# Value rows staged in a second place, first attention units split early, mask rows placed between the gathers

## What was changed

The value steps' pairs k = 2 to 5 (of 8) are staged in `M_TB` instead of `M_ST`, with a semaphore of their own; pairs 0, 1, 6 and 7 stay in `M_ST`. ScalarE does the splits of units 0 and 1 within the last value steps and runs one small exponential early; the projection functions are moved below the definition of `split` for that. TensorE waits for the copies of the first 14 value steps before unit 0's scores and for all 16 before unit 1's. VectorE does its splits 0 and 1 ahead of four waits. GpSimd waits for step 87 (before: 95) and writes both mask rows ahead of the gathers of sequence 1's keys.

```diff
--- before.py
+++ after.py
@@ -182,7 +182,7 @@
         pj_done, sq_ok, ms_ok, sc_ok = (sem(n) for n in ("pj_done", "sq_ok", "ms_ok", "sc_ok"))
         sd_ok, nw_ok, nf_ok, rs_ok = sem("sd_ok"), sem("nw_ok"), sem("nf_ok"), sem("rs_ok")
         ab_ok, rot_ok, rt_done, rt_cp, v_cp = (sem(n) for n in ("ab_ok", "rot_ok", "rt_done", "rt_cp", "v_cp"))
-        st_out = [sem("st_out0"), sem("st_out1")]
+        st_out, vt_out = [sem("st_out0"), sem("st_out1")], sem("vt_out")
         idx_ok, tr_in = sem("idx_ok"), sem("tr_in")
         k_in, v_in = [sem("k_in0"), sem("k_in1")], [sem("v_in0"), sem("v_in1")]
         q_in, vn_in = [sem("q_in0"), sem("q_in1")], [sem("vn_in0"), sem("vn_in1")]
@@ -207,6 +207,10 @@
         def slot_all(par, t=None):
             return v(M_ if t is None else t, par * SLOT, [512, 4], [1, 512])
 
+        def value_rows(c, q):
+            k = (c - 10) * 4 + q
+            return (M_TB + (k - 2) * 1024) if 2 <= k < 6 else (M_ST + (k % 2) * 1024)
+
         def next_slot(c):
 
             if isinstance(c, int) and c > 8:
@@ -375,8 +379,11 @@
                     dst = dap(knT, q * (8 * P * HK * S) + (c - 8) * 128, [[HK * S, P], [P * HK * S, 8], [1, 128]])
                 else:
                     dst = dap(qT, c * 128 + q * (8 * P * HQ * S), [[HQ * S, P], [P * HQ * S, 8], [1, 128]])
-                src = v(M_, M_ST + (q % 2) * 1024, *(([512, 2], [1, 512]) if late else ([128, 8], [1, 128])))
-                sp.dma_start(dst, src).then_inc(st_out[q % 2], 16)
+                if late:
+                    src = v(M_, value_rows(c, q), [512, 2], [1, 512])
+                else:
+                    src = v(M_, M_ST + (q % 2) * 1024, [128, 8], [1, 128])
+                sp.dma_start(dst, src).then_inc(vt_out if late and 2 <= (c - 10) * 4 + q < 6 else st_out[q % 2], 16)
 
             def chunk_moves(c, last, load, load_wo=None):
                 if last is not None:
@@ -421,7 +428,8 @@
 
 
             for par in range(2):
-                sp.wait_ge(st_out[par], 16 * NST // 4)
+                sp.wait_ge(st_out[par], 16 * (NROT // 4 + 2))
+            sp.wait_ge(vt_out, 64)
 
             def new_values(b, par):
                 t, o = VAL[par]
@@ -589,12 +597,12 @@
 
             gather_keys(0, 0, True)
             gather_values(0, 0, True)
-            gather_keys(1, 1, True)
-            pool.wait_ge(pj_done, NST)
+            pool.wait_ge(pj_done, NST - NT)
             mask_row(0, 0, True)
             mask_row(1, 1, True)
+            gather_keys(1, 1, True)
             for par in range(2):
-                pool.wait_ge(st_out[par], 16 * NST // 4)
+                pool.wait_ge(st_out[par], 16 * (NROT // 4 + 2))
             nc.gpsimd.memset(v(M_, VAL[1][1] + 4096, [1, 1024]), 0.0).then_inc(zero_ok, 1)
             gather_values(1, 1, True)
             with pool.Fori(1, B // 2) as i:
@@ -859,8 +867,6 @@
                 project_chunk(c, c % 2)
 
             pe.wait_ge(ab_ok, NROT)
-            pe.wait_ge(v_cp, NST - NROT)
-
             pe.wait_ge(rt_cp, NROT)
 
             def scores(i, u):
@@ -949,7 +955,9 @@
                     elif not known or i >= 1:
                         tails(i - 1, u + 16 - GU)
 
+            pe.wait_ge(v_cp, NST - NROT - 2)
             scores(0, 0)
+            pe.wait_ge(v_cp, NST - NROT)
             scores(0, 1)
             two_batches(0)
             with pe.Fori(1, B // 2 - 1) as i:
@@ -1200,25 +1208,25 @@
                     if not known or 0 <= s - 3 < NROT:
                         turned(s - 3, c if t >= 3 else c - 1, (t - 3) % NT)
                     if known and s >= NROT:
-                        stage_free(c, t)
-                        copy(wide(M_, M_ST + ((t // 2) % 2) * 1024 + (t % 2) * 512), bank(t % 4)).then_inc(v_cp, 1)
+                        k = (c - 10) * 4 + t // 2
+                        if t % 2 == 0 and k < 2:
+                            stage_free(c, t)
+                        elif t % 2 == 0 and k == 2:
+                            act.wait_ge(ab_ok, NROT)
+                        elif t % 2 == 0 and k >= 6:
+                            act.wait_ge(st_out[k % 2], 16 * (NROT // 4 + 1))
+                        copy(wide(M_, value_rows(c, t // 2) + (t % 2) * 512), bank(t % 4)).then_inc(v_cp, 1)
+                        if s == NROT + 3:
+                            nc.scalar.activation(stat[:, 49:50], cst[:, C_S:C_S + 1], ACT.Exp)
+                        if s == NST - 4:
+                            split(0, 0)
+                        if s == NST - 2:
+                            split(0, 1)
                     if t < 4 and not (known and c == NCH - 1):
                         chunk_job(next_slot(c)[0], 1 - par, t)
                     if t >= 4 and (not known or c < 8) and t % 2 == 0:
                         act.wait_ge(tp_done, c * 8 + (56 + t - 3))
                         copy(wide(A_, c * 2048 + (t - 4) * 512), bank(4)).then_inc(wj_act, 1)
...
 
             QIN = 16 * (2 + NPP - KG)
 
@@ -1237,6 +1245,18 @@
                     copy(rounded(M_QH + par * HQ * S + h * P, 2 * P), v(M_, M_QT + par * HQ * S + h * P, [1, 2 * P])).then_inc(qh_ok, 1)
                 copy(rounded_blocks(M_KS + (u % RING) * 2 * KEYS, ROUND),
                      v(A_, A_KT + par * KTB + h * S, [256, ROUND], [1, S])).then_inc(kh_ok, 1)
+
+            project_chunk(0, 0)
+            project_chunk(1, 1)
+            act.wait_ge(x1_out, 16)
+            for half in range(2):
+                act.wait_ge(kst_out[half], 64)
+            with act.Fori(1, 4) as i:
+                project_chunk(i * 2, 0)
+                project_chunk(i * 2 + 1, 1)
+            for c in range(8, NCH):
+                project_chunk(c, c % 2)
+
 
             def expo(i, u):
                 g = u % 2
@@ -1292,8 +1312,9 @@
                     if not known or i * 16 + u + RING < B * HK:
                         split(i, u + RING)
 
-            for u in range(RING):
+            for u in range(2, RING):
                 split(0, u)
+            act.wait_ge(vt_out, 64)
             expo(0, 0)
             two_batches(0)
             with act.Fori(1, B // 2 - 1) as i:
@@ -1697,11 +1718,6 @@
                 project_chunk(c, c % 2)
 
 
-            dve.wait_ge(rt_cp, NROT)
-            dve.wait_ge(v_cp, NST - NROT)
-            dve.wait_ge(wj_act, 64)
-            dve.wait_ge(tp_done, 128)
-
             def split(i, u):
 
                 par, h = (u // HK) % 2, u % HK
@@ -1744,8 +1760,13 @@
                     if not known or i * 16 + u + RING - 1 < B * HK:
                         split(i, u + RING - 1)
 
-            for u in range(RING - 1):
-                split(0, u)
+            split(0, 0)
+            split(0, 1)
+            dve.wait_ge(rt_cp, NROT)
+            dve.wait_ge(v_cp, NST - NROT)
+            dve.wait_ge(wj_act, 64)
+            dve.wait_ge(tp_done, 128)
+            split(0, 2)
             mask_min(0, 0)
             two_batches(0)
             with dve.Fori(1, B // 2 - 1) as i:
```

More of the change, by code:

```diff
@@ L1209, in project_chunk @@
                         copy(wide(A_, c * 2048 + (t - 4) * 512), bank(4)).then_inc(wj_act, 1)
[L1211 to L1220, removed]
             QIN = 16 * (2 + NPP - KG)
```

## The program it belongs to

```python
q = jnp.einsum('bsd,ed->bse', x, Wq).reshape(bsz, seqlen, HQ, D)
k = jnp.einsum('bsd,ed->bse', x, Wk).reshape(bsz, seqlen, HK, D)
v = jnp.einsum('bsd,ed->bse', x, Wv).reshape(bsz, seqlen, HK, D)
q = _rope(_rmsnorm(q, q_norm_w), pos)
k = _rope(_rmsnorm(k, k_norm_w), pos)
kc = k_cache[block_table].reshape(bsz, L, HK, D)
vc = v_cache[block_table].reshape(bsz, L, HK, D)
k_all = jnp.concatenate([kc, k], axis=1)
v_all = jnp.concatenate([vc, v], axis=1)
...
scores = jnp.einsum('bqhd,bkhd->bhqk', q, k_all) * SCALE
scores = jnp.where(valid[:, None, None, :], scores, -1e+30)
probs = jax.nn.softmax(scores, axis=-1)
o = jnp.einsum('bhqk,bkhd->bqhd', probs, v_all)
```

## The kernel as it stood

| | before |
|---|---|
| median of the timed runs | 1432.46 us |
| the profiled execution's own time | 1430.98 us |
| its span in the profile | 1429.1 us |
| PE busy (TensorE matmuls) | 1378.6 us (96%) |
| DVE busy (VectorE) | 937.5 us (66%) |
| ACT busy (ScalarE) | 940.2 us (66%) |
| POOL busy (GpSimd) | 594.0 us (42%) |
| mean DMA rate | 206 GB/s |
| share of PE in the chain that ended last | 89% |

### Profiler output for the unedited kernel

How to read it: one execution, slowest core, us unless ns; L and a number is a source line. 1 busy time by engine, 2 the same in 40 slices (tenths; PEclk the granted TensorE clock), 3 DMA queues, 4 the chain that set the end, 5 groups by cost and what they waited for, 6 DMA issues and landing times.

```text
span 1429.1 us, 31059 instructions
## 1 busy us (share of the span) xinstructions
PE 1378.6 (96%) x8757; PEld 1207.2 (84%) x8757; DVE 937.5 (66%) x2760; ACT 940.2 (66%) x2746; POOL 594.0 (42%) x680
## 2 busy tenths in 40 slices
PE   4999998999999997999999999999999999999999
PEld 3864556888888886899999999999999998888876
DVE  6426315777776760788888888888888885333344
ACT  3010115999999971898988898989888985333231
POOL 3100000333333357677777777777777740000000
PEclk8897999999999998999999999999999999999999
DMA  6700654555565449688888888888888894453301
GB/s 185 295 13 24 211 176 162 179 168 187 165 215 160 137 141 316 183 297 295 294 278 289 280 288 287 297 295 287 283 285 275 290 312 122 133 169 105 122 1 59
DMA packets 231144, 295.08 MB, mean 206 GB/s; under 512 B 29018, under 2 KB 167834, under 8 KB 231090
## 3 DMA queue, kind: packets, MB, share of 16 engines
q1 hardware_dynamic: 199890, 189.67, 40.6%
q0 software_dynamic: 31200, 104.73, 21.9%
HBM read 232.39 MB, written 61.95 MB: 206 GB/s over the span
## 4 chain that ended last, share of the span: by engine, by line
PE 89%; DVE 5%; ACT 2%; issue 2%; DMA 1%; SPq 1%; ACTq 0%; DVEq 0%
PE PS L613 74%; PE PS L610 15%; DVE R_ L1404 2%; ACT R_ L1086 1%; DMA scratch_vn<-M_ 1%; DVE A_ L1401 1%; DVE A_ L1404 1%; SPq L303 1%; DVE M_ L1407 1%; DVE A_ L1407 0%; DMA A_<-in_L_cond_log_dt 0%; ACT M_ L1086 0%; DMA scratch_knT<-M_ 0%; ACT A_ L1086 0%; DVE M_ L1404 0%
## 5 line engine op out<-in xcount | busy, mean ns | idle before, releaser
L613 PE MATMUL PS<-R_ 128*128 128x512 f32 (+4 forms) x2952 | 740.9, 394 | 19.2 <-DVE R_ L1404 10.4
L613 PEld LDWEIGHTS PS<-R_ 128*128 128x128 f32 (+3 forms) x2952 | 531.2, 190 | 113.1 <-issue 10.5
L1086 ACT ACTIVATE M_<-PS 128x512 f32<-128x512 f32 (+2 forms) x490 | 270.5, 554 | 148.5 <-PE PS L610 67.4
L610 PE MATMUL PS<-cst,M_ 128*128 128x128 f32 x1632 | 253.5, 278 | 9.6 <-DMA M_<-in_L_ffn_gate_w 2.4
L1404 DVE TENSOR_TENSOR R_<-A_,R_ 128x416 fp32r<-128x416 f32 (+2 forms) x312 | 210.4, 676 | 79.1 <-ACT R_ L1086 76.1
L565 POOL DMA_INDIRECT A_<-scratch_kT,idc x212 | 216.7, 1022 | 59.8 <-issue 55.6
L543 POOL TENSOR_TENSOR x1T<-x1T 128x512 f32<-128x512 f32 x80 | 103.2, 1289 | 330.5 <-DVE x1T L1404 330.4
L613 PE MATMUL PS<-M_ 128*128 128x128 f32 (+1 forms) x1408 | 227.2, 305 | 0.4 <-ACT M_ L1086 0.4
L1086 ACT ACTIVATE R_<-A_ 128x416 fp32r<-128x416 f32 (+2 forms) x312 | 183.6, 594 | 65.7 <-PE PS L613 60.3
L610 PEld LDWEIGHTS PS<-cst,M_ 128*128 128x128 f32 x1632 | 194.8, 143 | 21.7 <-issue 10.6
L613 PEld LDWEIGHTS PS<-M_ 128*128 128x128 f32 x1408 | 179.8, 192 | 29.1 <-issue 27.9
(11 more groups left out here) (107 smaller groups left out, 1091.0 us busy)
## 6 DMA issues: line engine op xcount, KB each, us to landing
A_<-scratch_kT SPq DMA_DIRECT2D x300, 128.0 KB
scratch_qT<-M_ SPq DMA_DIRECT2D x32, 512.0 KB, 3.0
M_<-scratch_qT SPq DMA_DIRECT2D x32, 512.0 KB
scratch_oT<-M_ SPq DMA_DIRECT2D x30, 512.0 KB
A_<-scratch_oT SPq DMA_DIRECT2D x8, 1920.0 KB, 10.6
A_<-scratch_kpad POOLq DMA_DIRECT2D x4, 2048.0 KB, 11.6
M_<-in_L_cond_k_cache SPq DMA_DIRECT2D x8, 1024.0 KB, 7.1
scratch_kT<-A_ SPq DMA_DIRECT2D x8, 1024.0 KB, 5.1
```

What stands on the lines that cost most here:

```text
L610: return nc.tensor.transpose(o, i, cst[0:rows, C_ID:C_ID + rows])
L613: return nc.tensor.matmul(o, l, r, start=start, stop=stop)
L1086: return nc.scalar.activation(o, i, ACT.Copy)
```

## Timing with the edit

New time over old: 0.9898, so faster.

The changed kernel takes 1418.56 us (median of 4 runs, 1417.91 to 1418.97) against 1432.66 us before (4 runs, 1432.23 to 1434.97). The ratio is 0.9898, with a 95% interval of 0.9881 to 0.9915, which is 12.2 to 17.0 us of saving. The forecast was 1421.4 us, between 1418.8 and 1426.5 us: right in direction and in most of its size, 2.8 us too high, and outside its range by 0.2 us.

The account below looks back on a forecast made before the run. TensorE was taken to set the end, its losses between projections and attention being lost outright. 8.4 + 2.2 + 2.0 - 1.0 = 11.6 us, taken as 11 us, gave 1421.4 us, between 1418.8 and 1426.5 us.

Parts of the forecast that it names:

- The idle time: TensorE before the last 48 value matmuls: places of their own for pairs 2 to 5 remove 8.36 us.
- its clock: Last 48 value matmuls, 13.19 us at clock 0.50: without the idle time about 2.2 us come back.
- The mask rows: GpSimd's mask rows, some 5 us, move to where they hold up no unit of the first sequence; no term.
- The hand-over by early splits and an early table load: From projections to unit 0's scores: scores follow the last projection at once, about 2 us more saved.
- The stall by late keys of sequence 1: Keys gathered some 5 us later, split wanted about 12 us earlier, DMA saturated: 1 us of stall deducted.
- The rest of the kernel: Everything outside the gap, its clock, the hand-over and the stall: the sum gives it no term.

Follow-up runs that it names:

- the second run: The full change once more, unchanged, on the chip of the run without the staging: 1415.90 us (6 runs) against 1430.32 us before, ratio 0.9912.

## Afterwards

### Why the forecast had the main mechanism right and the saving too small

The main cause of the saving: ScalarE no longer waits 17.96 us for a store of value rows, so TensorE no longer idles 8.36 us before the last 48 value matmuls, and mask rows written early let attention follow at once. In the traces the last value copy moved from 575.85 to 565.06 us and the first exponential from 580.14 to 567.78 us, 12.4 us; the spans differ by 12.3 us. With the staging alone undone the kernel took 1426.89 us against 1415.90 us for the full change and 1430.32 us before, on one chip. With only the staging kept it took 1429.63 us against 1433.03 us before: neither half brings the saving without the other.

**The idle time, said to be worth 8.36 us, and its clock, 2.2 us.** Right: 10.6 us were forecast for the two. The copy of the last value step came 10.79 us earlier, of which 0.12 us were there already at step 87, the last copy before the old gap. In the 5 us window after the old gap the granted clock was 0.50, the lower level of 1.2 GHz; in the changed kernel it is 1.00, and the value steps are one unbroken stretch. The Trainium skill's page "TensorE: Matmul & The Clock Gate" (Part 1: The HAM clock gate) says that activity releases the throttle and idleness brings it back; the trace agrees, with 8.36 us of idle time in front of the 0.50.

**The mask rows, said to move to where they hold up no unit.** Right, and worth more than the forecast let a reader see. It gave them no term of the sum, although without them the first terms can't be had: with the new staging alone the kernel took 1429.63 us against 1433.03 us, 3.4 us instead of 10.6 us, since the first mask operation waited for a row that was done at 576.25 us. With the rows moved too it took 1420.85 us.

**The hand-over by early splits and an early table load, said to bring 2.0 us.** About right: from the last value copy to the first exponential it took 4.29 us before and 2.72 us after, 1.6 us less. VectorE's mask operation sets what is left: it ended at 567.67 us, and the exponential started 0.11 us later, as it did when the kernel was run again. The trace puts the 0.94 us of waiting down to the store of staged value rows, and in the second run to VectorE.

**The stall by late keys of sequence 1, put at 1.0 us, with saturated DMA as its cause.** This step failed. DMA was as busy as feared (shares of 0.96 to 1.05 in the windows from 550 to 570 us), but in neither trace of the changed kernel did ScalarE wait for keys of sequence 1. Its waits for keys came later: 1.67 us in the first trace, which made the second loop turn 39.51 us instead of the 37.84 us of the rerun, and 0.2 us in all in the rerun.

```profile
640.10 0.42 ACT L1094 ACTIVATE R_<-M_ 128x256 fp32r<-128x256 f32 x1 [1.67 <-DMA A_<-scratch_kT]
```

What did cost time was the first loop turn (16 units) as a whole: 37.55 and 37.63 us in the two traces, against 35.93 us before. Two things are seen in it. The granted clock fell to 0.66 between 570 and 575 us, after TensorE's short waits of 1.06 and 0.69 us; and one VectorE operation took 1.56 us instead of 0.50 us next to a memset of GpSimd:

```profile
578.04 1.56 DVE L1428 TENSOR_SCALAR M_<-M_,stat 128x544 f32<-128x544 f32 x1
...
578.33 0.96 POOL L606 MEMSET M_<- 128x1024 f32 x1
```

What each of them cost isn't shown: with staging and early mask rows but no early splits, the clock of that window was 0.66 too and the operation took 1.32 us, yet the turn took 36.32 us. Counted from the copy of step 87, the change was ahead by 12.2 us at the first exponential and by 10.6 us sixteen units later, in both traces. So the deduction of 1.0 us had roughly the size of the 1.6 us that the first turn lost, by luck, for a stall that didn't come there.

**The rest of the kernel, which the sum left at nothing, and the range, which reached down to 1418.8 us.** This step failed as well: hand-over and first turn account for 10.6 us, the medians show 14.1 us, and the range had no term for what varies elsewhere. What comes ahead varies: the copy of step 87 lies between 542.16 and 547.23 us in eight traces, though only 0.12 us apart in the profiled pair. The attention stage varies too: the same loop code took 491.9 to 496.5 us for 13 turns in six traces, 496.5 us in that of before and 493.5 us in that of the changed kernel. This gain of 3.0 us made up for the 3.0 us lost in the first two turns (1.62 and 1.36 us), so that the last exponential is ahead by 12.36 us as the first one is; that the two agree is chance.

VectorE's split of 128x416 takes 1.01 us (once 0.94 us) instead of 0.59 us when it starts 0.2 to 0.45 us after the start of GpSimd's mask row, 15 times in the profiled run of before, 4 times in that of the changed kernel, and never when it was run again; each one goes with 0.29 to 0.38 us of its turn. The Trainium skill's page "SBUF — State Buffer" (Who interferes with whom) says that a VectorE instruction with two SBUF inputs contends with a GpSimd instruction that reads SBUF. The trace agrees, with all 15 slow splits inside mask rows, but only in part: splits that started about 1.05 us into a row took 0.58 us, where the exclusive lock that the page speaks of would have held them too.

**Open.** The profiled pair differs by 12.3 us, the medians by 14.1 us, and by 12.6 us (ratio) or 14.4 us (medians) on a second chip. The profiled run of before, 1430.98 us, was itself 1.7 us below its median, so part of the gap is spread, and no trace shows in which stage; whether the change also shifts the attention stage to fewer slow splits isn't settled. With the 30 later mask rows left out, and no slow split in either kernel, the difference was 14.1 us by the medians and 11.8 us by the ratios, which is too wide to say whether slow splits make the last 2 us.

### What to carry to other kernels

When an idle gap has one visible releaser, list what else the first work behind it needs and when each of these is ready: the gap shrinks only to the next latest one. Here, by the medians, 3.4 us came from the staging alone, 3.4 us from the other parts alone, and 14.4 us from all together (2.4, 2.6 and 12.6 us by the ratios). A range for a long pipelined stage needs a term for its own spread from run to run, which the shortest and longest loop turns of a single trace already show.

### What was unexpected of the hardware

Leaving out work of GpSimd made the kernel 7 us slower. Its 2.1 us mask row stood between a sequence's key gathers and its value gathers; without it ScalarE waited 14 times, 10.8 us in all, for keys. That the missing space between the gathers delays the keys is the likely reason, but no run isolates it.

Contention between VectorE and GpSimd depends on when in the other's instruction it starts. The slow pattern, in the timelines of VectorE and of GpSimd in the kernel before:

```profile
697.19 0.43 DVE L1404 TENSOR_TENSOR R_<-M_,R_ 128x256 fp32r<-128x256 f32 x1 [0.68 <-ACT R_ L1086]
697.62 1.01 DVE L1404 TENSOR_TENSOR R_<-A_,R_ 128x416 fp32r<-128x416 f32 x1
...
697.32 2.27 POOL L587 TENSOR_SCALAR M_<-cst,seqc 128x544 f32<-128x544 f32 x1
```

The split starts 0.30 us into the row and takes 1.01 us; the row itself takes 2.27 us. The fast pattern, in the second trace of the changed kernel:

```profile
687.29 0.58 DVE L1425 TENSOR_TENSOR R_<-A_,R_ 128x416 fp32r<-128x416 f32 x1
...
686.24 2.11 POOL L595 TENSOR_SCALAR M_<-cst,seqc 128x544 f32<-128x544 f32 x1
```

Where the split started 1.05 us into a row, as in 29 of the 30 later rows of that trace, it took 0.58 us and the row 2.11 us.

TensorE's clock also fell after little idle time: in the window from 570 to 575 us of the changed kernel it was 0.66, although TensorE had waited only 1.06 and 0.69 us just before. In the kernel before, one wait of 2.24 us, ended at 578.06 us, had no such effect: the windows from 575 to 585 us show 1.00. In the kernel with the staging alone, 7.04 us of idle time were followed by 0.50.
